# A gated recurrent unit with (z - 1) n in one VectorE instruction

**Trace summary.** The page is one execution under the profiler, slowest core; times in us unless marked ns, Lnnn a source line. Parts: engine busy times, 40 slices in busy tenths (PEclk is TensorE's granted clock), DMA queues, the critical chain, the costliest instruction groups (busy, mean ns, idle before and its releaser), DMA issues. The chain is left out here.

```text
span 1800.2 us, 31454 instructions
## 1 busy us (share of the span) xinstructions
PE 1633.8 (91%) x10634; PEld 1223.1 (68%) x10634; DVE 1448.3 (80%) x3408; ACT 1222.9 (68%) x2368; POOL 689.2 (38%) x873
## 2 busy tenths in 40 slices
PE   4898998989989898998989989899998989989896
PEld 2576776857667586776867768576675867768575
DVE  3698787887878888787887878878787887878875
ACT  2758667586776767668676675867768686675853
POOL 1243442425434243342524424253343534425243
PEclk8999999999999999999999999999999999999998
DMA  2001000010100101000010100101001010000000
GB/s 83 19 1 42 7 30 19 1 41 6 36 10 6 35 6 41 6 17 29 0 41 6 31 16 0 41 6 41 6 11 30 6 41 6 23 24 1 13 1 12
DMA packets 57646, 35.54 MB, mean 20 GB/s; under 512 B 2944, under 2 KB 53376, under 8 KB 57600
## 3 DMA queue, kind: packets, MB, share of 16 engines
q1 hardware_dynamic: 55728, 33.76, 6.3%
q10 hardware_dynamic: 1872, 1.19, 0.2%
HBM read 26.48 MB, written 8.45 MB: 19 GB/s over the span
## 5 line engine op out<-in xcount | busy, mean ns | idle before, releaser
L917 POOL TENSOR_TENSOR HTL<-HT,HTH 128x512 fp32r<-128x512 f32 x160 | 206.2, 1289 | 394.2 <-DVE HTH L1135 306.0
L923 POOL TENSOR_TENSOR XN<-XT,HT 128x512 f32<-128x512 f32 x160 | 222.3, 1389 | 120.8 <-ACT XT L766 120.8
L902 POOL TENSOR_TENSOR VE<-MV,EPSILON 128x4 f32<-128x4 f32 x128 | 35.0, 273 | 566.3 <-DVE MV L1012 566.3
L763 ACT ACTIVATE XT<-P,BRZ 128x512 f32<-128x512 f32 x160 | 110.4, 690 | 171.6 <-PE P L543 171.4
L503 PE MATMUL P<-HTH,WHHH 128*128 128x512 f32 x480 | 215.1, 448 | 0.0
L504 PE MATMUL P<-HTH,WHHL 128*128 128x512 f32 x480 | 189.3, 394 | 0.0
L1108 DVE SCALAR_TENSOR_TENSOR T<-P,BHH,XT 128x512 f32<-128x512 f32 x160 | 119.0, 744 | 79.1 <-ACT XT L763 79.1
L748 ACT ACTIVATE SC<-SC 128x512 f32<-128x512 f32 x256 | 146.7, 632 | 48.8 <-DVE SC L1062 48.1
L522 PEld LDWEIGHTS P<-A,H 128*128 128x128 f32 x1280 | 164.2, 191 | 15.4 <-ACT H L776 3.5
L1062 DVE TENSOR_TENSOR SC<-P,ADJT 128x512 f32<-128x512 f32 x256 | 162.8, 684 | 11.9 <-PE P L465 11.9
L522 PE MATMUL P<-A,H 128*128 128x128 f32 x1280 | 168.9, 275 | 0.0
(11 more groups left out here) (117 smaller groups left out, 4205.4 us busy)
## 6 DMA issues: line engine op xcount, KB each, us to landing
XIN<-in_x SPq DMA_DIRECT2D x32, 256.0 KB, 2.8
ADJ<-in_adj SPq DMA_DIRECT2D x32, 256.0 KB, 2.8
CAP<-cap_dram SPq DMA_DIRECT2D x32, 256.0 KB, 3.2
out<-OUT SPq DMA_DIRECT2D x32, 256.0 KB, 2.3
SC<-in_w2t ACTq DMA_DIRECT2D x1, 320.0 KB, 3.5
SC<-in_wiht ACTq DMA_DIRECT2D x1, 192.0 KB, 3.8
SC<-in_whht ACTq DMA_DIRECT2D x1, 192.0 KB, 4.9
W<-in_w ACTq DMA_DIRECT2D x2, 64.0 KB, 4.8
```

The source lines that it names most:

```text
L917: pool.tensor_tensor(S.HTL[:, :, :], S.HT[:, :, :], S.HTH[:, :, :].bitcast(F32), ALU.subtract).then_inc(S.s_htl, 1)
L923: pool.tensor_tensor(S.ZH[:, :, :], S.ZG[:, :, :], S.HT[:, :, :], ALU.mult)\
```

**Starting point.**

| what | value |
|---|---|
| median of the timed executions | 1794.31 us |
| lowest | 1794.13 us |
| span of the profiled execution, first to last instruction | 1800.2 us |
| TensorE matmul busy | 1633.8 us (91%) |
| VectorE busy | 1448.3 us (80%) |
| ScalarE busy | 1222.9 us (68%) |
| GpSimd busy | 689.2 us (38%) |
| mean granted TensorE clock | 0.978 |

**Computes.**

```python
def _gru_cell(m, h, w_ih, w_hh, b_ih, b_hh):
    gi = m @ w_ih.T + b_ih
    gh = h @ w_hh.T + b_hh
    i_r, i_z, i_n = jnp.split(gi, 3, axis=-1)
    h_r, h_z, h_n = jnp.split(gh, 3, axis=-1)
    r = jax.nn.sigmoid(i_r + h_r)
    z = jax.nn.sigmoid(i_z + h_z)
    n = jnp.tanh(i_n + r * h_n)
    return (1.0 - z) * n + z * h
A = (adj != 0).astype(x.dtype)
h = x
for l in range(weight.shape[0]):          # 5 layers
    m = jnp.einsum('bnd,de->bne', h, weight[l])
    agg = jnp.einsum('bij,bid->bjd', A, m)
    h = _gru_cell(agg, h, w_ih, w_hh, b_ih, b_hh)
```

**Change tried.** The instruction for one minus z and its semaphore go. The product becomes (z - 1) n, one scalar_tensor_tensor that waits for z and n, and the two instructions for the new state subtract it from z h. The order of VectorE's other steps stays.

```diff
-            def one_minus_z(S, i, l):
-                dve.wait_ge(S.s_zg, LAYERS * i + l + 1)
-                dve.tensor_scalar(S.OMZ[:, :, :], S.ZG[:, :, :], -1.0, 1.0, ALU.mult, ALU.add)\
-                    .then_inc(S.s_omz, 1)
-
...
             def n_share(S, i, l):
-                dve.wait_ge(S.s_omz, LAYERS * i + l + 1)
+                dve.wait_ge(S.s_zg, LAYERS * i + l + 1)
                 dve.wait_ge(S.s_ng, LAYERS * i + l + 1)
-                dve.tensor_tensor(S.Q[:, :, :], S.NG[:, :, :], S.OMZ[:, :, :], ALU.mult)\
+                dve.scalar_tensor_tensor(out=S.Q[:, :, :], in0=S.ZG[:, :, :], scalar=1.0,
+                                         in1=S.NG[:, :, :], op0=ALU.subtract, op1=ALU.mult)\
                     .then_inc(S.s_q, 1)
...
             def new_high(S, i, l):
...
-                dve.tensor_tensor(S.HTH[:, :, :], S.Q[:, :, :], S.ZH[:, :, :], ALU.add)\
+                dve.tensor_tensor(S.HTH[:, :, :], S.ZH[:, :, :], S.Q[:, :, :], ALU.subtract)\
                     .then_inc(S.s_hth, 1)
...
             def new(S, i, l):
...
-                dve.tensor_tensor(S.HT[:, :, :], S.Q[:, :, :], S.ZH[:, :, :], ALU.add)\
+                dve.tensor_tensor(S.HT[:, :, :], S.ZH[:, :, :], S.Q[:, :, :], ALU.subtract)\
                     .then_inc(S.s_ht, 1)
...
                 at(n_input, second, n - 1, 1)
-                at(one_minus_z, second, n - 1, 1)
                 at(n_share, second, n - 1, 1)
...
-                at(one_minus_z, first, n - 1, 2)
                 at(reset, first, n - 1, 2)
...
```

More of the change, by code:

```diff
@@ L91, in __init__ @@
         self.R, self.ZG = self.XT[:, 0], self.XT[:, 1]
-        self.OMZ, self.ZH = self.XN[:, 0], self.XN[:, 1]
+        self.ZH = self.XN[:, 1]
         self.NG, self.Q = self.OT[:, 0], self.OT[:, 1]
@@ L171, in __init__ @@
         self.s_zg = done("zg")
-        self.s_omz = done("omz")
         self.s_zh = done("zh")
@@ L1207, in one_round @@
                 at(n_input, first, n - 1, 0)
-                at(one_minus_z, first, n - 1, 0)
                 at(aggregate_low, second, n - 1, 0)
@@ L1215, in one_round @@
                 at(n_input, second, n - 1, 0)
-                at(one_minus_z, second, n - 1, 0)
                 at(aggregate_low, first, n - 1, 1)
@@ L1222, in one_round @@
                 at(reset, first, n - 1, 1)
-                at(one_minus_z, first, n - 1, 1)
                 at(n_input, first, n - 1, 1)
@@ L1244, in one_round @@
                 at(n_input, second, n - 1, 2)
-                at(one_minus_z, second, n - 1, 2)
                 at(n_share, second, n - 1, 2)
@@ L1251, in one_round @@
                 at(n_input, first, n - 1, 3)
-                at(one_minus_z, first, n - 1, 3)
                 at(n_share, first, n - 1, 3)
@@ L1259, in one_round @@
                 at(n_input, second, n - 1, 3)
-                at(one_minus_z, second, n - 1, 3)
                 at(n_share, second, n - 1, 3)
@@ L1265, in one_round @@
                 at(reset, first, n - 1, 4)
-                at(one_minus_z, first, n - 1, 4)
                 at(inter, second, n)
@@ L1285, in one_round @@
                 at(capped, second, n, 0)
-                at(one_minus_z, second, n - 1, 4)
                 at(times_adj, second, n, 1)
```

**Predicted.** The prediction took TensorE to bound the five recurrent layers; 20 us from its waits for VectorE and 8 us from the round's end took 1794 us to 1766, between 1747 and 1787 with 8 chances in 10.

**After the run.** Change in run time: -0.65%.

The changed kernel took 1785.8 us (median of six executions, 1779.09 to 1790.48) beside 1795.71 us for the kernel before, a ratio of 0.9935 with an interval of 0.9912 to 0.9959. Run again beside it in another session it took 1786.31 us beside 1793.94, a ratio of 0.9944 with an interval of 0.9923 to 0.9965. One of the six executions of the kernel before took 3675.9 us; without it their median is 1795.32 us. So the change is faster by 8 to 10 us by the medians, about 0.6%: the right way, within the range, and about a third of the 28 us of the sum.

The account below looks back on a forecast made before the run.

Parts of the forecast that it names:

- TensorE bounds the layers, and VectorE only feeds it: In the five recurrent layers, TensorE's matmul line is always busy; shorter VectorE work is worth only the TensorE gaps it closes.
- The new product costs no more than the old one: On VectorE, a scalar_tensor_tensor of about 744 ns replaces the 788 ns product, saving 7 us over 160 instructions.
- 128 us less for VectorE: VectorE loses about 128 us, some 7% of the span: 121.3 us of removed instructions plus 7 us from the product.
- Much of the removed work was a filler: Where the product waits for the tanh anyway, VectorE's 28.7 us idle time grows by perhaps half of what was removed.
- TensorE's waits for VectorE are worth 20 of 38 us: Waits for new state (19.8 us), aggregate's low part (15.6) and state's high part (2.9) total 38.3; 20 counted as gain.
- such a wait behind ScalarE: A TensorE gap closed can open another behind ScalarE, so only 20 of the 38.3 us of waits were counted.
- The packed end of a round is worth 8 us: VectorE is packed with attention and last-norm work there; one instruction less per slot saves about 0.25 us, 8 us altogether.

**Why the forecast had the direction right and the size wrong.**

The change itself was worth 6 us, and the rest of the 8 to 10 us measured came through TensorE's clock. With two small matmuls a round added to both kernels, after which the clock fell in no round of their profiled executions, the kernel before took 1785.19 us and the changed one 1779.18. A round in which the clock stayed up became shorter by 0.38 us (107.87 to 107.49), which is the same 6 us over 16 rounds; it came from three places where TensorE had waited for the low part of the aggregate, held up on VectorE by one minus z or by the product that used it (0.47 us together), less about 0.1 us lost at a fourth. The forecast was a gain of 28 us, to 1766: 20 us from TensorE's waits for VectorE and 8 us from the end of a round. Its steps:

**TensorE bounds the layers, and VectorE only feeds it: right.** In a slice of 10 us in the middle of the layers the matmul line is busy for 10.00 us before and after, while VectorE went from 8.53 to 7.16. Of 111 us of VectorE's busy time removed, 6 reached the end.

**The new product costs no more than the old one: right.** 741 ns against 788. With the removed instruction put back, its result unused, a round took 107.89 us, as before the change (107.87); so the new forms by themselves gave nothing. The forecast of 128 us less for VectorE was right for the sum of the durations (121.3 for one minus z, 7.5 for the product), but its busy time fell by 110.9: neighbouring records of VectorE overlap, for 212.8 us in all before and 192.4 after.

**Much of the removed work was a filler: right.** VectorE's idle time for the tanh grew from 28.7 us to 75.7, near the half of the removed work that was forecast, and that for the aggregate's copy from 69.6 to 119.0 us: 96 us of the 111 turned into idle time at these two places. The second of them, before and after:

```profile
L1099 DVE TENSOR_TENSOR AGL<-P,AGH 128x512 fp32r<-128x512 f32 x160 | 109.5, 684 | 69.6 <-ACT AGH L759 69.6
...
L1098 DVE TENSOR_TENSOR AGL<-P,AGH 128x512 fp32r<-128x512 f32 x160 | 109.5, 685 | 119.0 <-ACT AGH L758 119.0
```

**TensorE's waits for VectorE are worth 20 of 38 us: this term was mis-sized.** The forecast took 20 us of gain from 38.3 us of waits. They were the weight load's waits, and by the profile's attribution 25.0 us of them did go: 15.2 ahead of the low part of the aggregate, 9.8 ahead of the state's transposes. The matmuls gained 6 us: that is what this term measured. A weight load runs ahead of its matmul, so its wait is first taken out of that lead. The kernel before at such a place, TensorE's and the weight load's timeline (L541's matmul, then the low part's):

```profile
1183.79 0.19 PEld L541 LDWEIGHTS P<-AGH,VL 128*128 128x128 f32 x1
1184.01 0.39 PE L541 MATMUL P<-AGH,VL 128*128 128x512 f32 x1
...
1184.42 0.19 PEld L543 LDWEIGHTS P<-AGL,VH 128*128 128x128 f32 x1 [0.44 <-DVE AGL L1099]
1184.42 0.50 PE L543 MATMUL P<-AGL,VH 128*128 128x512 f32 x1
1184.52 0.19 PEld L545 LDWEIGHTS P<-AGL,VH 128*128 128x128 f32 x1
1184.75 0.39 PE L545 MATMUL P<-AGL,VH 128*128 128x512 f32 x1
...
1184.98 0.40 PE L547 MATMUL P<-AGH,VH 128*128 128x512 f32 x1
```

And the changed kernel at the same place (line numbers are one lower):

```profile
417.71 0.19 PEld L540 LDWEIGHTS P<-AGH,VL 128*128 128x128 f32 x1
417.93 0.39 PE L540 MATMUL P<-AGH,VL 128*128 128x512 f32 x1
417.94 0.19 PEld L542 LDWEIGHTS P<-AGL,VH 128*128 128x128 f32 x1
...
418.16 0.39 PE L542 MATMUL P<-AGL,VH 128*128 128x512 f32 x1
...
418.61 0.39 PE L546 MATMUL P<-AGH,VH 128*128 128x512 f32 x1
```

In a full stream a load starts 0.22 us ahead of its matmul. The wait of 0.44 us used that lead up. From the start of the last high-part matmul to the third one behind it the stream took 0.97 us (1184.01 to 1184.98) against 0.68 (417.93 to 418.61): a wait of 0.44 cost 0.29. The Trainium skill, "TensorE: Matmul & The Clock Gate", in the section "Step-by-step: what each phase is for", says that weight loads are pulled ahead of running matmuls while the matmuls stay in order; these rows agree.

A shorter wait cost nothing. Ahead of the second slot's state in layer 1, a weight load of the kernel before waited 0.21 us, and the first transpose still started 0.23 us behind the matmul ahead of it, as it did in the changed kernel, where that wait is gone (last two lines):

```profile
1202.64 0.39 PE L549 MATMUL P<-AGL,VH 128*128 128x512 f32 x1
1202.80 0.43 PEld L371 LDWEIGHTS P<-IDENT,HT 128*128 128x128 f32 x4 [0.21 <-DVE HT L1141]
1202.87 0.60 PE L371 MATMUL P<-IDENT,HT 128*128 128x128 f32 x4
...
436.29 0.40 PE L548 MATMUL P<-AGL,VH 128*128 128x512 f32 x1
436.52 0.60 PE L370 MATMUL P<-IDENT,HT 128*128 128x128 f32 x4
```

Compared matmul by matmul over a round at the upper clock, 0.30 us came from the second slot's aggregate in layer 0 (the place with the wait of 0.44 us), 0.08 and 0.09 from the first slot's aggregate in layers 2 and 3, and about 0.1 was lost again at the first slot's state in layer 0: 0.37 of the 0.38. Of the 9.8 us of the state's waits no gain reached the matmuls.

The loss has its cause one step further on. With the gates earlier, the next transposes met the new state later than they could have used it: in layer 0 the second slot's gates came 0.30 us earlier, counted from the start of the round, and the copy of the first slot's new state only 0.19. The tanh stood behind two norm activations on ScalarE. With those two put behind it a round became shorter by another 0.09 us, from 107.49 to 107.40. The forecast did allow for such a wait behind ScalarE, but it was the smaller part of the error; the larger was to take a weight load's wait for a wait of the matmuls.

**Work removed or work moved.** In layer 0 the change alone gave 0.21 us of the 0.38 a round. Moving the same instruction behind the other slot's aggregate, with nothing removed, gave 0.22 (107.65 us). Swapping steps in two more layers, so that the aggregate stood ahead of the product, took away the aggregate's waits and made the round 0.3 us longer than before the change, because the new state came late. What counted in these places was which instruction TensorE had to wait behind, not how much VectorE had to do.

**The packed end of a round is worth 8 us: wrong.** The forecast counted 0.25 us for each of the two instructions removed there, in layer 4. The change in layer 4 alone gave 0.03 us a round, half a microsecond in all, and that is within the spread. VectorE was busy there, but the chain goes through ScalarE: the second slot's product started as soon as the tanh was done, with the removed instruction and without it, and its wait for the tanh grew from 0.51 to 0.86 us. Its line in the kernel before, and in the one with the change in layer 4 alone:

```profile
1238.75 0.69 DVE L1128 TENSOR_TENSOR OT<-OT,XN 128x512 f32<-128x512 f32 x1 [0.51 <-ACT OT L771]
...
1233.40 0.69 DVE L1132 SCALAR_TENSOR_TENSOR OT<-XT,OT 128x512 f32<-128x512 f32 x1 [0.86 <-ACT OT L772]
```

In the profile of the kernel before, TensorE's largest waits in that stretch end on ScalarE too (31.6 us of weight-load waits for the exponentials, 30.8 for the last norm).

**Not in the sum: the clock.** In the profiled executions the granted clock fell once in 13 of 15 rounds before and in 5 after, always at the same place in the round, 1.8 to 2.8 us behind the end of a matmul wait of 1.05 us that is followed by shorter ones, mostly of about 0.33 and 0.68 us. Such a round was longer by 1.3 us before and by 1.8 us after. That accounts for about 8 of the 13.6 us between these two spans. Over many executions the share varies: the kernel before took 1789.69 us at a mean clock of 0.986 and 1800.76 at 0.978. So the gain measured is 6 us of shorter rounds and, by difference, 2 to 4 us of falls that did not happen or cost less. Why the changed kernel had fewer of them stays open.

**What to carry to other kernels.**

A wait of the weight load is not a wait of the array: price it by the starts of the matmuls on either side, in a round without it, before it enters a sum. When an engine only feeds the bound one, look for the instruction that stands ahead of what the bound engine waits for; moving it may give what removing it gives, and the rest of the work removed turns into idle time. In a loop that repeats to hundredths of a microsecond, compare rounds at the same granted clock, and treat the number of rounds in which it falls as an effect of its own, with its own remedy: here two small matmuls in the waits ahead of the fall were worth as much as the change or more (12 us in the kernel before, 7 in the changed one).

**What the runs showed of the hardware.**

In the rounds the clock fell with no single matmul wait longer than 1.05 us in the 20 us ahead of the fall. TensorE's timeline of the changed kernel around a fall at 391.1 us (the last line's wait of 0.68 us comes behind its start), and its busy time by stretch around it (granted clock 1.00 in the first stretch, and about 0.5, which is 1.2 GHz, in the second):

```profile
387.23 1.04 PE L443 MATMUL P<-IDENT,XT 128*128 128x128 f32 x8
389.31 0.39 PE L464 MATMUL P<-YTH,XTS 64*128 64x256 f32 x2 [1.05 <-ACT XN L743]
...
390.38 0.39 PE L464 MATMUL P<-YTH,XTS 64*128 64x256 f32 x2 [0.33 <-DVE YTL L1075]
...
391.80 1.94 PE L477 MATMUL P<-SC,XN 128*32 128x128 f32 x32 [0.68 <-ACT SC L747]
```

```profile
388.00:391.00 3.00, 1.62 (x19) 1.15 (x17) 2.73 (x5) 3.00 (x7) 0.00 (x0) 1.00 0.00 0
391.00:396.00 5.00, 4.33 (x55) 3.47 (x56) 3.89 (x7) 3.01 (x6) 0.00 (x0) 0.51 0.00 0
```

In the 3 us ahead of it the matmul line was busy for 1.62. Waits of these lengths stand in every round, with a fall and without one, so which rounds fall depends on more than the waits; in the four kernels with rounds of 107.40 to 107.66 us and no matmuls added 2 to 6 of 15 rounds fell, in the four with 107.84 to 108.17 us it was 8 to 13. Most of these counts are from one execution, and executions of one kernel differ, so they show a tendency at most; why was not settled. The Trainium skill, "TensorE: Matmul & The Clock Gate", in Part 1, says that the clock depends on how busy TensorE has recently been. The two fillers of 0.70 us, with which no round of a profile fell, agree.

VectorE and GpSimd slow each other. The Trainium skill, "SBUF — State Buffer", in the section "Who interferes with whom", says that some VectorE instructions, tensor_scalar among them, can contend with GpSimd for a shared pair of ports, and that any with two inputs in SBUF contends with a GpSimd instruction that reads SBUF. The trace agrees: the removed tensor_scalar took 389 to 1415 ns, and without it GpSimd's z h went from 1266 to 1543 ns (mean 1389) to 1265 to 1301 (mean 1280), a gain of 17 us that no engine was waiting for.
